# Row sums stored and spread by ScalarE's queue, and bwd rounded earlier in the second batch

### What does this kernel compute?

```python
def _gnn(features, A1, A2, W, W_edges, b):        # features = relu(layernorm(x)), A1 = A2 = adj
    eye = jnp.zeros_like(A1) + jnp.eye(N)
    shifted = jnp.roll(eye, 1, axis=0)
    A_fwd = [A1, A2, shifted]
    A = jnp.stack(A_fwd + [jnp.swapaxes(a, 1, 2) for a in A_fwd] + [eye], axis=0)
    HW = jnp.einsum('bnf,rfo->rbno', features, W[:, :F]) + jnp.einsum('rd,rdo->ro', W_edges, W[:, F:])[:, None, None, :]
    AHW = jnp.einsum('rbnm,rbmo->rbno', A, HW)
    return jnp.max(AHW, axis=0) + b
...
return x + _gnn(relu(layernorm(x)), adj, adj, W, W_edges, b)
```

### What was edited?

`store_sums` and `spread_sums` move from SyncE's program to ScalarE's, in every batch. The store stands right behind `take_sums`. The spread stands behind the second rounding of the next batch's transposed adjacency (in the last batch behind the fill for `BWD[0]`, in the first behind `join_first`), with one more wait, for the last fill that read the same buffer. In the second batch (`second`), `round_bwd` moves ahead of the two fills for `FWD`, and `take_sums` moves ahead of the fill for `BWD[0]`. TensorE's program and VectorE's stay the same.

```diff
--- before.py
+++ after.py
@@ -252,19 +252,6 @@
                 wait(sp, a_turned[C - 1], b - 3)
                 load_by_blocks(a_blocks[q], adj[b, :, (C - 1) * P:], a_blocks_loaded[q])
 
-            def store_sums(k, q):
-
-                sp.wait_ge(sum_rows_ready, 2 * k + q + 1)
-                sp.dma_start(sums_dram[q][:, :], sum_rows[q][:]).then_inc(sums_stored[q], 16)
-
-            def spread_sums(k, q):
-
-
-                sp.wait_ge(sums_stored[q], 16 * (k + 1))
-                sp.dma_start(sum_all[q][:].rearrange("p t n -> p (t n)"),
-                             sums_dram[q].rearrange("s p -> (s p)").unsqueeze(0).to_broadcast([P, 2 * N])
-                             ).then_inc(sums_spread[q], 16)
-
             def store(k, q):
                 sp.wait_ge(out_ready, 2 * k + q + 1)
                 store_by_blocks(out[2 * k + q, :, :], o_sb[q], out_stored[q])
@@ -292,17 +279,13 @@
                 load_w(BWD, w_rest_loaded)
                 reload_x(0, 0)
                 reload_a(0, 0)
-                store_sums(0, 0)
                 load_a_blocks(1, 0)
-                spread_sums(0, 0)
                 reload_x(0, 1)
                 load_by_blocks(bias_sb, bias, bias_loaded)
                 load_xp(0, 0)
                 load_a_blocks(1, 1)
                 load_xp(0, 1)
-                store_sums(0, 1)
                 reload_a(0, 1)
-                spread_sums(0, 1)
 
             def step(k, q, more):
 
@@ -310,10 +293,7 @@
                     reload_x(k, q)
                     load_xp(k, q)
                     load_a_blocks(k + 1, q)
-                store_sums(k, q)
-                if more:
                     reload_a(k, q)
-                spread_sums(k, q)
                 store(k - 1, q)
                 if not more:
                     load_xp(k, q)
@@ -486,6 +466,20 @@
                 wait(act, sums_stored[q], 16 * k)
                 act.activation(sum_rows[q][:], turned_ps[0:S, 0:P], ACT.Copy).then_inc(sum_rows_ready, 1)
 
+            def store_sums(k, q):
+
+                act.wait_ge(sum_rows_ready, 2 * k + q + 1)
+                act.dma_start(sums_dram[q][:, :], sum_rows[q][:]).then_inc(sums_stored[q], 16)
+
+            def spread_sums(k, q):
+
+                act.wait_ge(sums_stored[q], 16 * (k + 1))
+
+                wait(act, filled[BWD[1]], 2 * k + q - 1)
+                act.dma_start(sum_all[q][:].rearrange("p t n -> p (t n)"),
+                              sums_dram[q].rearrange("s p -> (s p)").unsqueeze(0).to_broadcast([P, 2 * N])
+                              ).then_inc(sums_spread[q], 16)
+
             def fill(k, q, r, to, after_it, cols=slice(0, N)):
 
                 act.wait_ge(sums_spread[q], 16 * (k + 1))
@@ -508,12 +502,14 @@
                 act.wait_ge(w_loaded, 2 * 16)
                 round_w(slice(0, W_EYE))
                 take_sums(0, 0, rel_ps[1])
+                store_sums(0, 0)
                 round_at(*ahead, 0)
                 round_at(*ahead, 1)
                 normalise(*ahead)
                 round_fwd(0, 0)
                 act.wait_ge(c_ready, 1)
                 join_first(0, 0)
+                spread_sums(0, 0)
                 round_at(*ahead, 2)
                 round_ht(*ahead)
                 act.wait_ge(w_rest_loaded, 2 * 16)
@@ -532,7 +528,9 @@
                 join_first(k, q)
                 if not second:
                     take_sums(k, q)
+                    store_sums(k, q)
                 if second:
+                    round_bwd(*prev)
                     act.wait_ge(joined[EYE[1]], b)
                 else:
                     act.wait_ge(joined[BWD[0]], b - 1)
@@ -543,21 +541,22 @@
                     ahead = after(k, q)
                     normalise(*ahead)
                 if second:
-                    round_bwd(*prev)
                     round_a(k, q, 2)
                     round_a(k, q, 3)
+                    take_sums(k, q, rel_ps[1])
+                    store_sums(k, q)
                 act.wait_ge(joined[FWD[0]], b)
                 fill(*prev, BWD[0], rel_ps[BANK[BWD[0]]], filled[BWD[0]])
                 if left:
                     round_at(*ahead, 0)
-                    if second:
-                        take_sums(k, q, rel_ps[1])
                 else:
+                    spread_sums(k, q)
                     round_fwd(k, q)
                 act.wait_ge(joined[FWD[1]], b)
                 fill(*prev, BWD[1], rel_ps[BANK[BWD[1]]], filled[BWD[1]])
                 if left:
                     round_at(*ahead, 1)
+                    spread_sums(k, q)
                     round_ht(*ahead)
                     round_fwd(k, q)
                     for j in range(C):
```

### What did one profiled run look like?

One profiled execution on the slowest core, in us unless ns is written; L12 is line 12 of the kernel. 1 busy time (PEld: TensorE's weight loads), 2 busy tenths in 40 slices (PEclk: granted clock), 3 DMA queues, 4 the chain that ended last, 5 costly groups with the idle time before them and its releaser, 6 DMA issues.

```text
span 213.0 us, 4978 instructions
## 1 busy us (share of the span) xinstructions
PE 203.6 (96%) x1013; PEld 166.2 (78%) x1013; DVE 188.3 (88%) x400; ACT 186.5 (88%) x469; POOL 171.4 (80%) x181
## 2 busy tenths in 40 slices
PE   7899989999999999999999999999999999999980
PEld 5688857888878888888888888888888888788860
DVE  4798399998989989998999989999899989889783
ACT  4799979899999999999999999999999999999550
POOL 1565889979797988979797997979799797979341
PEclk9999999999999999999999999999999999999998
DMA  6998779897797989799798989889898989162726
GB/s 220 305 329 200 101 133 330 156 254 137 232 226 204 239 158 291 146 299 177 241 220 223 229 162 267 155 259 206 264 210 218 228 165 273 28 139 38 170 32 94
DMA packets 120320, 42.38 MB, mean 199 GB/s; under 512 B 100743, under 2 KB 110071, under 8 KB 120311
## 3 DMA queue, kind: packets, MB, share of 16 engines
q1 hardware_dynamic: 118688, 41.57, 81.0%
q10 hardware_dynamic: 1623, 0.71, 1.2%
HBM read 38.00 MB, written 4.26 MB: 198 GB/s over the span
## 4 chain that ended last, share of the span: by engine, by line
PE 82%; DVE 8%; POOL 3%; issue 2%; ACT 2%; DMA 1%; DVEq 0%; ACTq 0%; POOLq 0%
PE rel_ps L847 11%; PE rel_ps L849 11%; PE rel_ps L848 11%; PE at_ps L821 8%; PE bwd_ps L847 6%; PE bwd_ps L849 6%; PE bwd_ps L848 6%; PE fwd_ps L847 6%; PE fwd_ps L849 6%; PE fwd_ps L848 6%; PE turn_ps L832 3%; DVE at_lo L643 2%; DMA x_sb<-in_x 1%; DVE best L672 1%; DVE stats L615 1%
## 5 line engine op out<-in xcount | busy, mean ns | idle before, releaser
L351 POOL TENSOR_TENSOR a_lo<-a_sb,a_hi 128x512 fp32r<-128x512 f32 x62 | 80.8, 1325 | 20.2 <-ACT a_hi L439 20.2
L492 ACT ACTIVATE rel_ps<-sum_all,c_col 128x512 f32<-128x512 f32 (+1 forms) x63 | 41.6, 674 | 5.6 <-DVE best L672 4.9
L672 DVE TENSOR_TENSOR best<-rel_ps,best 128x512 f32<-128x512 f32 x62 | 42.3, 683 | 3.3 <-PE rel_ps L849 2.3
L439 ACT ACTIVATE a_hi<-a_sb 128x512 fp32r<-128x512 f32 x64 | 39.6, 634 | 2.0 <-DMA a_sb<-in_adj 2.0
L643 DVE TENSOR_TENSOR at_lo<-at_ps,at_hi 128x512 fp32r<-128x512 f32 x48 | 32.7, 685 | 2.6 <-ACT at_hi L452 1.9
L452 ACT ACTIVATE at_hi<-at_ps 128x512 fp32r<-128x512 f32 x48 | 28.4, 591 | 3.3 <-PE at_ps L821 3.2
L847 PE MATMUL bwd_ps<-a_hi,h_hi 128*128 128x512 f32 x64 | 26.6, 416 | 1.0 <-POOL a_lo L351 0.5
L366 POOL TENSOR_TENSOR xb_sb<-xp_sb,bias_sb 128x512 f32<-128x512 f32 x16 | 23.2, 1451 | 5.2 <-DMA xp_sb<-in_x 5.2
L847 PE MATMUL fwd_ps<-at_hi,h_hi 128*128 128x512 f32 x64 | 26.6, 415 | 0.0
L669 DVE SCALAR_TENSOR_TENSOR best<-rel_ps,c_col,best 128x512 f32<-128x512 f32 x32 | 23.8, 744 | 1.6 <-PE rel_ps L849 1.3
L849 PE MATMUL bwd_ps<-a_hi,h_lo 128*128 128x512 f32 x64 | 25.2, 394 | 0.0
(11 more groups left out here) (105 smaller groups left out, 471.4 us busy)
## 6 DMA issues: line engine op xcount, KB each, us to landing
a_sb<-in_adj SPq DMA_DIRECT2D x28, 512.0 KB, 4.1
sum_all<-sums_dram SPq DMA_DIRECT2D x16, 512.0 KB, 5.9
x_sb<-in_x SPq DMA_DIRECT2D x16, 256.0 KB, 5.2
xp_sb<-in_x SPq DMA_DIRECT2D x64, 64.0 KB, 2.9
out<-o_sb SPq DMA_DIRECT2D x60, 64.0 KB, 5.1
a_blocks<-in_adj SPq DMA_DIRECT2D x56, 64.0 KB, 2.4
a_sb<-in_adj SPq DMA_DIRECT2D x6, 256.0 KB, 4.9
a_sb<-in_adj ACTq DMA_DIRECT2D x2, 256.0 KB, 3.6
```

The costliest lines, as they stand in the source:

```text
L351: pool.tensor_tensor(a_lo[q][:, j, :], a_sb[q][:, j, :], a_hi[q][:, j, :].bitcast(fp32), ALU.subtract).then_inc(a_lo_ready[j], 1)
L439: act.activation(a_hi[q][:, j, :], a_sb[q][:, j, :], ACT.Copy, accum_out=sums[q][:, 0, j:j + 1]).then_inc(a_hi_ready[j], 1)
L492: act.activation(to[:, cols], sum_all[q][:, 0 if r in FWD else 1, cols], ACT.Copy, scale=c_col[:, r:r + 1]).then_inc(after_it, 1)
L672: dve.tensor_tensor(best[q][:], held[:], best[q][:], ALU.max).then_inc(joined[r], 1)
```

### How fast was the old version?

| | |
|---|---|
| median of 3 runs | 217.66 us (217.0 to 218.84) |
| profiled execution: its time, its span | 214.86 us, 213.0 us |
| TensorE matmul (PE) busy | 203.6 us (96%) |
| VectorE (DVE) busy | 188.3 us (88%) |
| ScalarE (ACT) busy | 186.5 us (88%) |
| GpSimd (POOL) busy | 171.4 us (80%) |
| PE's share of the chain that ended last | 82% |
| all DMA on SyncE's queue: share of 16 engines | 81.0% |
| sum_all<-sums_dram, median issue to landing | 5.9 us, x16 |
| PE busy in 36 to 180 us | 144.0 of 144 us |

### Did it help?

Change in run time: +2.5%.

The changed kernel took 222.27 us (median of 10 runs, 220.63 to 223.33), the kernel before 216.83 us beside it (10 runs, 215.57 to 218.84). The ratio is 1.0248, 95% interval 1.0206 to 1.029: 5.4 us slower. Ratios and intervals in this document are computed from the fast runs alone, so they can differ a little from the quotient of the medians. The profiled execution took 222.0 us with a span of 220.2 us; that of before had 214.86 and 213.0 us.

The account below looks back on a forecast made before the run. The prediction took TensorE to bound the kernel, without a gap from about 30 us on. It summed 217.66 + 4.2 - 0.7 + 0.1 = 221.3 us, with 216.3 to 225.5 us holding it 8 times in 10.

Parts of the forecast that it names:

- The fill starts 0.5 us later: ScalarE's repeated step: the store waits for the copy's end and takes 0.38 us to issue, so the first fill starts near 61.35.
- 0.26 us to spare, so TensorE waits 0.3 us in each of 14 steps: Third batch to last: first fill ended 0.26 us ahead of TensorE's pass; now TensorE waits about 0.3 us, 4.2 us in all.
- The spread costs nothing: Later in the step, the spread's issue of some 5 us can run behind a 0.59 us rounding; given nothing.
- Rounding bwd first frees 0.7 us: Second batch's step: a late fill holds TensorE up for 0.78 us; rounding bwd first frees about 0.7 us.
- 0.1 us at the end for the later spread: Last step: spread issued about 1.5 us later, against a landing time of 5.9 us; an estimated 0.1 us added.
- The way named against the forecast: ScalarE's queue issues the store while fills go on, or lost 0.5 us finds slack; only second batch's gain stays, 216.9 us.

### Why was the prediction right, and which of its terms missed?

The main cause, as forecast: the store of the row sums was put on ScalarE between the copy of the sums and the first fill. A repeated step took 12.66 us instead of 12.27 us, 5.1 us over the 13 steps from the third turning of the sums to the last. With the store alone moved to ScalarE in the kernel before, the steps took 12.66 us and the kernel 221.79 us; with everything else of the change kept and the store issued behind the two fills, the steps were back at 12.27 us and the kernel took 216.13 us, no different from the kernel before (ratio 0.9981, 0.9936 to 1.0026). TensorE was busy without a gap in these steps before, so a fill that comes later than the room ahead of its pass costs the time in full.

In what follows the sixteen turnings of the sums on TensorE, one per batch, cut the profiled executions: the start is the time from the first to the third (22.86 us before, 24.05 us changed), the end that from the last to the end of the span (17.81 and 18.60 us).

The prediction said 221.3 us, 3.6 us more than the 217.66 us it started from. Measured were 222.27 beside 216.83 us, 5.4 us more. The way the time went and its main cause were as forecast; that the sum came within 1.0 us is in part luck, since it started from a median of three runs 0.8 us above that of the ten. In the profiled executions the steps grew by 5.1 us where 4.2 was forecast, the start by 1.2 us where it was to shrink by 0.7, and the end by 0.8 us where 0.1 was forecast. Step by step:

- "The fill starts 0.5 us later": right. Behind the start of the copy it began after 0.67 us instead of 0.18, 0.49 us later. An added wait for the copy with no transfer made 0.12 us of it and cost nothing (steps of 12.28 us); the rest, 0.37 us, belongs to the issue: its row is 0.27 us long, 0.1 us shorter than the SyncE row from which the prediction took it, and the fill follows 0.10 us behind its end.
- "0.26 us to spare, so TensorE waits 0.3 us in each of 14 steps": the gap was about right, and a term behind it was missing. The prediction's own times give 0.52 - 0.26 = 0.26 us, rounded up to 0.3; unrounded, 14 steps make 3.6 us and not 4.2. It also took the room from the end of the fill. In the changed kernel TensorE's pass starts 0.75 us behind the fill's start when it has to wait; before it was 0.93 us, so the room was 0.18 us, and 0.49 - 0.18 = 0.31 us is the gap in the step at 62 us. Over the fourteen steps the gap is 0.23 to 0.35 us, 0.28 us on average. What was missing is that the first pass behind a gap takes 0.10 us longer to the next. Both together make the 0.39 us of a step. Instead of 4.2 us for 14 steps the term is 5.1 us for 13, and the fourteenth lies in the end.
- "The spread costs nothing": right in the repeated steps, wrong in the first batch, which the prediction passed over. There the spread stands behind ScalarE's own work and behind a wait for the store's landing (0.82 us of idle ScalarE). It was issued at 18.25 instead of 16.56 us, the second batch's fills waited for it (0.73 us), and TensorE for them (0.82 us). With both ends' transfers back on SyncE the start was 1.66 us shorter, and 1.0 us shorter than a second execution of the same first two batches, in which the spread was issued at 17.55 us.
- "Rounding bwd first frees 0.7 us": the mechanism was right and the size too small, 1.03 us in the kernel that has this part alone. It did not reach the time. In the changed kernel two things stood against it, the late first spread and the store in front of the fill for `BWD[0]`: the start is 24.05 us against 22.86 before, 22.39 with the first batch's transfers on SyncE, and 21.83 with no transfer moved at all. In the kernel with this part alone the time was no better either (ratio 1.0018, 0.9973 to 1.0064); in its profiled execution the next step waited 2.18 us for sums that had not landed, and whether the earlier step or a late transfer made that wait is open.
- "0.1 us at the end for the later spread": too small. The end grew by 0.8 us. With the store behind the fills and the spread still late it was 0.3 us longer than before, with the store alone moved, whose last gap lies in the end, also 0.3 us, and with the last batch's store and spread on SyncE 0.1 us shorter. In the changed kernel's timeline ScalarE waits 2.06 us there for the spread:

```profile
205.12 0.34 ACTq L479 DMA_DIRECT2D sum_all<-sums_dram  x1
...
209.19 1.30 ACT L486 ACTIVATE rel_ps<-sum_all,c_col 128x512 f32<-128x512 f32 x2 [2.06 <-DMA sum_all<-sums_dram]
```

- The way named against the forecast (216.9 us), in which the issue hides behind ScalarE's work, is real, though not at this place. Placed behind the two fills in ScalarE's program, the same store was issued while the first fill ran (at 61.42 us, the fill from 61.29 to 61.96 us), and the steps lost nothing. Placed between copy and fill it waited for the copy, and the fill, behind it in the same program, started only after it.

The Trainium skill says of this, in "DMA: Bandwidth & Descriptors", section "Issuing engines are not separate DMA queues", that DMAs from several engines share the same 16 DMA engines and that issuing from several only saves the sequencer's time. The traces agree: the transfers of SyncE's and ScalarE's queues took 81.0% and 1.2% of the 16 engines' time before and 68.0% and 14.5% after, nearly the same sum. What moved was the sequencer's time, to ScalarE, which at this place had 0.18 us of room. In "Perfetto Trace Analysis", section "DMA Instruction — HWDGE (DVE, Sync)", it says that the reported end of such an instruction is when the sequencer is free for the next; the rows agree, with the fill 0.10 us behind the issue's end (62.96 + 0.27 = 63.23, fill at 63.33).

One difference is not explained. The two profiled spans differ by 7.2 us (5.1 in the steps, 1.2 in the start, 0.8 in the end, 0.1 ahead of them), and the medians by 5.4 us. The profiled execution of the kernel before (214.86 us) was faster than each of the ten timed runs beside the changed kernel, and the kernel with the store behind the fills has a span 0.8 us above its span but a median 0.4 us below the median beside it. Five kernels were profiled in which SyncE issues the spreads of the second and third batch, and three of them show one wait of 1.6 to 2.3 us for the sums in the third or fourth batch's step; none of the three in which ScalarE issues them does. That would fit, but the one kernel made to test it, with the second batch's spread issued on SyncE ahead of a 1 MB reload, took the same time (ratio 0.9993, 0.9956 to 1.0031), so it is argued and not shown. The record has one more sign: of the 38 timed executions of the kernel before beside the experiments, four had a mean granted clock below 0.99 (0.985 to 0.987), and they are four of the five longest (218.6 to 219.18 us). Which of the two brings the other is open.

### What carries over to other kernels?

An engine that computes could issue a DMA here at no cost where its program had something already dispatched to run beside it and nothing urgent behind it. A wait for the engine's own result followed by an issue, ahead of urgent work, was the costly place: measure the room of the next consumer from start to start (here 0.18 us) and compare it with wait and issue together (0.49 us). The busy share did not show it: ScalarE's fell here, from 88% to 84%.

When a transfer moves into the program of another engine, look at the first and the last round by themselves. Its new neighbours there differ from those in the loop, and here the span's start and end, which hold these two rounds, grew by another 1.2 us (0.5 us in a second execution of the same start) and 0.8 us.

A gain in front of a transfer may be turned into waiting: an earlier step needs its data earlier too. Here the start became 1.03 us shorter and the next step waited 2.18 us for its sums, though one execution can't tell how much of that the gain brought about.

### What did the runs show of the hardware that was not expected?

- A wait of ScalarE for its own preceding copy costs little: the next instruction started 0.30 us behind the copy's start instead of 0.18 us, with a copy of 0.27 us.
- TensorE pays for a gap twice: after it, the first pass of a group took 0.33 us to the next start where 0.23 us is usual here, and that was a quarter of the loss in each step. The weight load of that pass had waited for the fill too: it starts together with the pass (64.08 us), where in the kernel before it started 0.22 us ahead (61.54 and 61.76 us). With only a wait added on ScalarE it started 0.07 us ahead (63.89 and 63.96 us), the pass itself had no gap, and the next one followed after 0.27 us. That fits a weight load that is no longer hidden; no run separates it.
- The 4 KB store of the first batch, issued at 13.52 us from ScalarE's queue, let ScalarE go on only at 18.25 us; from SyncE's queue, issued at 13.42, the spread that waits for it went out at 16.56. The DMA engines were busy for 0.90 and 0.99 of that stretch (12 to 24 us). So even 4 KB took up to 4.7 us to land there, and at most 3.1 us in the other case. That is not shown to come from the queue: over the eight kernels the spread went out 3.1 to 3.7 us behind this store from SyncE's queue, and 3.2, 4.1 and 4.7 us behind it from ScalarE's.
